# Gated delta: ScalarE scales the key scores while copying them out of PSUM, VectorE multiplies four matrices in one instruction

**Profiler page.** The page is one execution under the profiler, slowest core; times in us unless marked ns, Lnnn a source line. Parts: engine busy times, 40 slices in busy tenths (PEclk is TensorE's granted clock), DMA queues, the critical chain, the costliest instruction groups (busy, mean ns, idle before and its releaser), DMA issues. The chain is left out here.

```text
span 2355.6 us, 69704 instructions
## 1 busy us (share of the span) xinstructions
PE 1938.4 (82%) x27964; PEld 1282.5 (54%) x28024; DVE 1428.0 (61%) x2983; ACT 996.0 (42%) x2623; POOL 538.3 (23%) x506
## 2 busy tenths in 40 slices
PE   7998399999748999999999999999999983465520
PEld 4444255555425676666666666767676763444410
DVE  5565644444446877776767767767678744544423
ACT  4444122222234655655555646555556531123310
POOL 3111000000001223232323323232323230222254
PEclk9999699999778999999999999999999995699965
DMA  5000000000100000000000000000000000355533
GB/s 123 1 1 1 11 25 30 30 27 29 52 9 13 12 21 13 22 13 23 12 22 13 22 13 22 22 13 12 22 22 3 12 2 19 92 158 166 164 98 90
DMA packets 65047, 85.56 MB, mean 36 GB/s; under 512 B 18027, under 2 KB 53468, under 8 KB 64700
## 3 DMA queue, kind: packets, MB, share of 16 engines
q1 hardware_dynamic: 58044, 63.86, 9.3%
q0 software_dynamic: 6144, 16.79, 2.4%
q10 hardware_dynamic: 560, 0.71, 0.1%
HBM read 70.05 MB, written 11.27 MB: 35 GB/s over the span
## 5 line engine op out<-in xcount | busy, mean ns | idle before, releaser
L1280 DVE SCALAR_TENSOR_TENSOR c_cv<-bank,c_cw,c_cv 128x510 f32<-128x510 f32 (+2 forms) x384 | 285.0, 742 | 27.4 <-ACT c_cv L1233 22.9
L1205 PE MATMUL bank<-XT,c_wq 128*128 128x512 f32 x512 | 258.7, 641 | 39.1 <-DVE c_cv L1280 20.9
L788 PE MATMUL bank<-XT,b_wgu 128*96 128x512 f32 x512 | 225.1, 592 | 1.1 <-ACT b_rs L813 1.1
L1607 POOL TENSOR_TENSOR R<-R,c_rp 128x512 f32<-128x512 f32 x64 | 81.3, 1271 | 454.7 <-ACT c_rp L1576 454.7
L1205 PEld LDWEIGHTS bank<-XT,c_wq 128*128 128x128 f32 x512 | 95.6, 202 | 132.2 <-issue 103.9
L1233 ACT ACTIVATE c_cv<-bank,c_cw 128x512 f32<-128x512 f32 x128 | 87.5, 683 | 185.9 <-PE bank L1205 185.8
L896 DVE TENSOR_TENSOR b_hh<-b_sg,bank 96x512 f32<-96x512 f32 x64 | 43.6, 683 | 180.8 <-ACT b_sg L819 180.4
L788 PEld LDWEIGHTS bank<-XT,b_wgu 128*96 128x96 f32 x512 | 83.3, 163 | 123.1 <-issue 120.6
L819 ACT ACTIVATE b_sg<-bank 96x512 f32<-96x512 f32 x64 | 38.0, 593 | 227.7 <-PE bank L788 227.7
L800 PE MATMUL bank<-b_wd,b_hh 96*128 96x256 f32 x512 | 117.8, 383 | 14.4 <-DVE b_hh L896 14.4
L1549 PE MATMUL bank<-c_wo,c_gt 128*128 128x256 f32 x512 | 126.2, 391 | 1.3 <-DVE c_gt L1590 1.3
(11 more groups left out here) (333 smaller groups left out, 4231.3 us busy)
## 6 DMA issues: line engine op xcount, KB each, us to landing
d_wgu<-in_d_wgu SPq DMA_DIRECT2D x64, 192.0 KB, 2.4
c_wq<-in_c_wq SPq DMA_DIRECT2D x16, 512.0 KB, 4.3
ye<-d_ye SPq DMA_DIRECT2D x64, 128.0 KB, 1.7
b_wgu<-in_b_wgu SPq DMA_DIRECT2D x32, 192.0 KB, 2.4
d_wd<-in_d_wd SPq DMA_DIRECT2D x64, 96.0 KB, 2.1
c_wz<-in_c_wz SPq DMA_DIRECT2D x16, 256.0 KB, 2.7
c_wo<-in_c_wo SPq DMA_DIRECT2D x16, 256.0 KB, 2.8
b_wd<-in_b_wd SPq DMA_DIRECT2D x32, 96.0 KB, 2.1
```

Of the source, the lines that this page charges most:

```text
L788: last = nc.tensor.matmul(bank[2 * half + part][0:B_FF, :], wgu[:, u, k, part * B_FF:(part + 1) * B_FF], mem.XT[:, k, half * 512:half * 51 ...
L1205: last = nc.tensor.matmul(b[:], wq[:, s, k, ct * P:(ct + 1) * P], mem.XT[:, k, p * 512:p * 512 + 512], start=k == 0, stop=k == KT - 1)
L1280: nc.vector.scalar_tensor_tensor(out=acc[:, :, back:], in0=src[:, :, 0:SEQ - back], scalar=cw[:, s, ct, w:w + 1], in1=acc[:, :, back:], op ...
L1607: nc.gpsimd.tensor_tensor(r, r, rp[:, n, :], ALU.add).then_inc(added, 1)
```

**Timings so far.**

| | before |
|---|---|
| median of 3 runs | 2352.11 us (2347.64 to 2364.21) |
| the profiled execution: its time, its span | 2357.4 us, 2355.6 us |
| mean granted TensorE clock over the span | 0.918 |
| busy share of the span: TensorE, its weight loads | 82%, 54% |
| busy share: VectorE, ScalarE, GpSimd | 61%, 42%, 23% |
| first and last start of the products that the change touches (L1458) | 695.7 us, 1886.8 us |

**Task.**

```python
q = inv_scale ** 2 * _rms_norm(q)
k = inv_scale * _rms_norm(k)
q = jnp.repeat(q, R, axis=2)          # R = 2
k = jnp.repeat(k, R, axis=2)
beta = jax.nn.sigmoid(b_gate)
g = -jnp.exp(A_log) * jax.nn.softplus(a_gate + dt_bias)

def step(Sst, inp):
    q_t, k_t, v_t, g_t, beta_t = inp
    Sst = Sst * jnp.exp(g_t)[..., None, None]
    kv = jnp.einsum('bhk,bhkv->bhv', k_t, Sst)
    delta = (v_t - kv) * beta_t[..., None]
    Sst = Sst + k_t[..., None] * delta[:, :, None, :]
    o = jnp.einsum('bhk,bhkv->bhv', q_t, Sst)
    return (Sst, o)
```

**Modification.** ScalarE copied both halves of a score bank (q·k and k·k, 512 columns) with one instruction. After the change it copies the q·k half into `gr` (256 columns), waits for `nrm_ready`, and writes the k·k half four times 128 columns into `gk`, each multiplied by the weight of its tile and value head. VectorE then multiplies decay and scaled scores four matrices at a time with one tensor_tensor, where it ran four scalar_tensor_tensor of 128x128. GpSimd reads `gr` in its new shape.

```diff
-        gr = sb("gr", [P, 4, 2, P])
+        gr, gk = sb("gr", [P, 4, P]), sb("gk", [P, 8, P])
...
                 until(act, u_ready[1 - p], 2 * (j + p))
                 until(act, p_ready[1 - p], 2 * (j + p))
-                nc.scalar.copy(gr[:, 2 * st_[1]:2 * st_[1] + 2, :, :].rearrange("p i a t -> p (i a t)"), b[:]).then_inc(f_free[f], 1)
+                view = b[:].rearrange("p (i a t) -> p i a t", i=2, a=2)
+                nc.scalar.copy(gr[:, 2 * st_[1]:2 * st_[1] + 2, :], view[:, :, 0, :])
+                act.wait_ge(nrm_ready, h + 1)
+                for q in range(4):
+                    a, r = 2 * st_[1] + q // 2, q % 2
+                    last = nc.scalar.activation(gk[:, 4 * st_[1] + q, :], view[:, q // 2, 1, :], ACT.Copy, scale=wgt[:, s, p, a, r:r + 1])
+                last.then_inc(f_free[f], 1)
...
             if k in ("u0", "u1"):
                 x = int(k[1])
-                dve.wait_ge(nrm_ready, h + 1)
-
                 dve.wait_ge(f_free[x], FB * h + 4)
                 dve.wait_ge(e_ready[p], 2 * j + x + 1)
-                for q in range(4 * x, 4 * x + 4):
-                    a, r = q // 2, q % 2
-                    last = nc.vector.scalar_tensor_tensor(out=up[:, p, q, :], in0=ex[:, p, q, :], scalar=wgt[:, s, p, a, r:r + 1],
-                                                          in1=gr[:, a, 1, :], op0=ALU.mult, op1=ALU.mult)
-                last.then_inc(u_ready[p], 1)
+                four_x = slice(4 * x, 4 * x + 4)
+                nc.vector.tensor_tensor(up[:, p, four_x, :], ex[:, p, four_x, :], gk[:, four_x, :], ALU.mult).then_inc(u_ready[p], 1)
```

More of the change, by code:

```diff
@@ L1404, in pool_solve @@
                 by_tile = lambda ap: ap[:, p, 4 * x:4 * x + 4, :].rearrange("p (i r) t -> p i r t", r=C_R)
-                nc.gpsimd.tensor_tensor(by_tile(pm), by_tile(ex), gr[:, 2 * x:2 * x + 2, 0:1, :].to_broadcast([P, 2, C_R, P]),
+                nc.gpsimd.tensor_tensor(by_tile(pm), by_tile(ex), gr[:, 2 * x:2 * x + 2, :].unsqueeze(2).to_broadcast([P, 2, C_R, P]),
                                         ALU.mult).then_inc(p_ready[p], 1)
```

**Estimate beforehand.** The prediction took TensorE, busy for 770 of 800 us, to bound the stage. A net stall of 1.0 us over 32 units, 32 us, less about 4 given back by VectorE, gave 2380 us, 28 more; range 2345 to 2405.

**After the run.** The edit cost 2.9% of the run time.

| | before | after |
|---|---|---|
| median of the first runs | 2350.62 us (2347.64 to 2364.21) | 2425.51 us (2406.67 to 2432.32) |
| ratio, 95% interval | | 1.0294 (1.0222 to 1.0366) |
| more runs of both, on another occasion | 2358.82 us (2352.01 to 2381.19) | 2406.99 us (2405.38 to 2428.95), 1.0213 (1.0158 to 1.0268) |
| the profiled execution: its time, its span | 2357.4 us, 2355.6 us | 2432.3 us, 2430.5 us |
| mean granted clock over the span | 0.918 | 0.906 |

The kernel became slower by some 2 to 3%. The windows of the same stretch as in the earlier trace rows, after the change: busy time (instructions) by engine, granted clock, DMA share, GB/s.

The account below looks back on a forecast made before the run.

Parts of the forecast that it names:

- Wait and work together: Score banks ahead of the transposes of v: waiting for GpSimd's weights plus 1.45 us copies stalls TensorE about 1.4 us per unit.
- That wait is swallowed: 1.0 us is left: Ahead of the next unit's decay matmuls: TensorE's existing 0.4 us wait for VectorE absorbs part of the 1.4 us stall.
- Shorter VectorE work may give back about 4: Where a convolution or product holds TensorE: VectorE's shorter products return about 4 us of the 32 us over 32 units.
- The way out that the prediction named: VectorE's chain behind the exponentials paces the period, absorbing the stall; 0.9 us saved in 32 units: 2323 us; faster by over 1%: 0.13.

**Why the prediction missed.**

The prediction was 2380 us, 28 us slower, from a stall of TensorE of 1.0 us net in each of 32 units, less 4 us that VectorE would give back. Measured were 75 us at first and 48 on a second occasion. The direction and the place of the stall held; the sum did not. The first profiles differ by 74.9 us: 40.8 in the stretch from the first to the last score copy with its low-clock share taken off, 13.6 of low clock in that stretch, 19.2 ahead of it and 1.3 behind it. (The low-clock share is the sum over the 31 periods of 1 less the granted clock, times the length.)

**The main cause** is the one that was forecast: ScalarE waits for GpSimd's weights and then empties each score bank in 1.5 us (0.37 for the half copy, 1.14 for the scaled ones) where one copy took 0.59. The banks are held all the while, so TensorE starts the transposes of v late and the next unit's projection 1.29 us late (9.69 us for 8.40 after a fixed point in the period). Over 31 periods 1.29 us make 40.0 us, and the stretch, low clock taken off, grew by 40.8 us (1158.4 to 1199.2), in a second profile by 40.1.

**Wait and work together: held.** The stall was put at 1.4 us in a unit. In one unit of the timeline it is 0.82 us ahead of the first bank's transposes and 0.58 ahead of the second's, 1.40 in all; that the sum agrees so well is in part luck, as the prediction had 0.5 and 0.9. Over all 32 units TensorE waited there for 35.1 us, 1.1 in each. With nothing but ScalarE's wait for the weights added to the kernel before, the stretch grew by 10 us; with the whole change except that wait (older weights taken), by 20; with both, by 47 to 54.

**"That wait is swallowed: 1.0 us is left": wrong.** This is the step that failed. The prediction took off 0.4 us in each of 32 units, 13 us in all, because the rows of before showed TensorE waiting 0.4 us for VectorE ahead of the decay matmuls, the first work of the next period (those rows had it 16 times in some 21 units, so even they gave less). There was no such wait. These are the rows of TensorE there, before the change:

```profile
1495.50 1.04 PE L1221 MATMUL bank<-masks,c_cv 128*128 128x128 f32 x8
1496.96 0.39 PE L1318 MATMUL bank<-c_right,c_left 30*128 30x512 bf16 x1 [0.42 <-DVE c_os L1521]
1497.28 0.39 PE L1317 MATMUL bank<-c_blocked,identb 128*128 128x512 bf16 x1
1497.60 0.38 PE L1318 MATMUL bank<-c_right,c_left 30*128 30x512 bf16 x1
```

Each unit has two matmuls of L1317, each ahead of one of L1318; here the first is missing. Over the whole kernel the line has 64 weight loads and only 32 matmul records:

```profile
L1317 PEld LDWEIGHTS bank<-c_blocked,identb x64: 95/96/105, 691.5 to 1882.3; 128*128 128x128 bf16 x64
L1317 PE MATMUL bank<-c_blocked,identb x32: 389/389/609, 692.3 to 1882.3; 128*128 128x512 bf16 x32
```

and after the change:

```profile
L1323 PE MATMUL bank<-c_blocked,identb x64: 376/389/634, 714.8 to 1957.6; 128*128 128x512 bf16 x64
```

The "wait" of 0.42 us is the place of a matmul of 0.39 that left no record. After the change all 64 records are there and the wait is not; nor is it in the kernel before with VectorE's wide products alone, whose trace has all 64 as well. No wait was there to swallow any of the stall: 1.29 us of it came through per period, where the prediction kept 1.0.

**"Shorter VectorE work may give back about 4": wrong, and small.** With VectorE's wide products alone put into the kernel before, it took 2353.73 us, ratio 1.0003 (0.9968 to 1.0037). After the change VectorE has 0.9 us less to do in most periods, and nothing shows that TensorE gained by it.

**The clock was not in the sum.** The prediction put it at nothing. In the stretch the low-clock share rose from 30.6 to 44.2 us (38.0 in the second profile), 7 to 14 us. The clock fell where TensorE had stood still: at the loop's jump, with the stalls of the transposes just ahead of it (the granted clock of that period went from 0.92 to 0.89), and in some of the periods ahead of the jump (1.00 to 0.96). That the stalls are what brought it down there is likely, but no run shows it by itself. Ahead of the stage, in code that is the same, TensorE was at its lower clock from 64 to 122 us in the first profile of the change and for some 7 us in the kernel before; that part came out 19.2 us longer. In the second profile the clock was back by about 73 us, and the part was 1.5 us longer. The Trainium skill ("TensorE: Matmul & The Clock Gate", Part 1, What's actually happening) lists two states of TensorE's clock gate, with effective clocks of 1.2 and 2.4 GHz; the trace agrees: stretches of 6 us show 0.50 or 1.00, and other values (0.60, 0.84) only where the clock changes within them.

**The way out that the prediction named,** that the stall would be absorbed because VectorE's chain paces the period, did not occur.

**Room on ScalarE** was not in the prediction either. With the banks freed first by a whole copy and the scaling done behind the v copies, the stall was gone (0.5 us in all) and the kernel still took 2423.55 us: the exponentials then came 2.3 us late, and TensorE waited 38.2 us for VectorE's convolution (18.4 in the change) and 15.4 for a copy of ScalarE (1.3) instead. The Trainium skill ("Perfetto Trace Analysis", Optimizing Tensor Performance, Matmuls) wants independent groups of matmuls to rotate through PSUM banks so that emptying one overlaps the next group; here two banks do rotate, and the 35.1 us of waits show the overlap falling short when emptying takes 1.5 us in place of 0.6, behind a wait.

What stays open: whether any order of ScalarE's steps has room for this scaling, where the 14 us go that the change without its wait still cost at full clock, and what decides how long the first part of the kernel stays at the low clock.

**What to carry to other kernels.**

Count not only an engine's busy share but the room at the point where the work is put: before the change ScalarE was busy for 58% of the time from 1100 to 1900 us and still had little room between the scores and the exponentials, and a wait and a longer copy that cost 10 and 20 us singly cost about 50 together. Before a short wait in a trace is booked as slack, compare the count of the matmul's records with that of its weight loads: a gap just as long as a missing instruction may be no wait at all. And when a difference is larger than its mechanism, take the granted clock by stretch, also in the parts that the change doesn't touch.

**What the runs showed of the hardware that was not expected.**

In the first part of the kernel, in the first profile of the change, TensorE stayed at the lower clock for some 58 us while from 66 to 120 us its records show it busy without a break (6.00 of 6 us in each window). With the scaled copies by the older weights it stayed there for 116 us; in the kernel before it rose again after some 7 us. After the change TensorE waits 1.23 to 1.26 us for the convolution in every fourth period: in the first profile the lower clock followed within 0.6 us in three of six such periods (a granted clock of 0.96), and in the second profile in none of six (1.00).

The scaled copies of 128x128 took 1.14 us for four, the half copy of 128x256 0.37, the whole copy of 128x512 0.59: ScalarE pays about 0.3 us for each 128 columns in an instruction of its own, and about 0.15 for each in a wide one.
